# Stage borders of a two-layer vision tower: where a maximum is taken, what idle engines are given, and when weights and late tiles are handled

## The chip, the core and the metric

The kernel runs on one core of a Trainium2 chip. The core has five engines that run their own instruction queues and meet at semaphores: TensorE (PE in the rows; PEld is its weight load), VectorE (DVE), ScalarE (ACT), GpSimd (POOL) and SyncE (SP, which here only issues DMAs). The metric is the device time of one execution in microseconds, the median of several runs.

## The reference

64 images of 3 x 128 x 128 go through a patch embedding (64 tokens of width 256 per image), and then four residual blocks, each on a layer norm of h:

```python
h = tok(x)                        # patches @ W.T + b
h = h + attn0(layernorm(h))       # 16 heads, 4 kv groups, rope
h = h + ffn0(layernorm(h))        # act_qdq: scale = max(|x|)/32767 over the WHOLE tensor
h = h + attn1(layernorm(h))       # a global and a local attention, rms norms
h = h + ffn1(layernorm(h))        # top-2 of 32 prototypes, low-rank maps
```

In `ffn0`, `x`, `gate`, `up`, `gate * sigmoid(gate)` and their product are each rounded to 16 bits with one scale, which is the maximum over all tokens. So each of these steps must know a maximum over everything before it can start. The three FFN weights are rounded to 4 bits in blocks of 32.

## The kernel before

4096 tokens are 32 tiles of 128 tokens. The program is a row of blocks; at the end of a block all engines meet before the next begins. The order in each engine's queue is written out by hand: `over` runs a `step` for each tile, in which the parts of several tiles stand in a fixed order (software pipelining by "lags"), the first `peel` steps written out, the rest as a loop.

1. `patch_phase` (to 350.8 us): embedding and first attention. SyncE issues all first loads in the order patches, `w_patch`, patches, `b_patch`, `identity`, tables, three FFN weights (L292 to L299); TensorE waits once for weights, bias and identity (`w_patch_loaded`, 48, L308), and later patch tiles are loaded when their buffer's last product is done (L304). In the tail of the pipeline, step 35, `beside` (L394) has TensorE turn the FFN weights by 36 transposes into the four banks of `sc`, and ScalarE copies them out (`turn_weights`, L139). GpSimd raises variances to the power -0.5 and rounds the FFN weights.
2. `gate_up_phase` (to 540): `x` is rounded by its maximum, turned, and multiplied with the gate weights in 8 groups of 512 tokens, six chunks each; then the same with the up weights, beside sigmoid and gating. The maximum of x: VectorE reduces along the row (L1615), GpSimd's `partition_all_reduce` over the partitions (L1515), VectorE makes scale and inverse (L1617, L1619), and `quantise` (L1621) writes a group.
3. `mix_phase` (to 599): the product of gate and up, and its maximum.
4. `down_phase` (to 682): 26 tiles are rounded (VectorE, L1895), made whole (ScalarE, L1852), multiplied (TensorE, L1868) and added to h (VectorE, L1900). The last six tiles (`LATE_TILES`) are only rounded and made whole, after the loop (L1858), into `late_whole`; their products are made at the start of the next stage. ScalarE then loads its table (L1860), VectorE scales columns of a weight (L1939).
5. `layer_phase` (to the end): second attention and experts. TensorE begins with products of late tiles (L1137), one per step, and from step 2 on turns the normalised x (L1144) before each; VectorE's statistics (L1358) go to GpSimd (L1305 to L1309), back to VectorE (L1371), and on to TensorE.

## Time and profile before

| what | us |
|---|---|
| median of 3 runs | 1238.44 (1238.41 to 1239.97) |
| the profiled execution, its own time | 1239.6 |
| its span in the profile | 1237.6 |
| busy: TensorE / VectorE / ScalarE / GpSimd | 1091.7 / 996.4 / 682.5 / 327.6 |

The times of the rows count from the span's start. A timeline row has start, duration, engine, line, operation, output<-inputs, shapes and count (several instructions of a kind are merged); in brackets stands how long the engine had been idle before it, and what ended that wait. "issue" means that the engine waited for nothing that the profile shows. A busy share of a stage says little on the borders, where most engines are idle.

### The profile page before, as it was taken

Reading aid. Unit: us, or ns where it says so; the run is one execution under the profiler, and the core shown is the slowest. Engines: PE = TensorE matmul, PEld = TensorE weight load, DVE = VectorE, ACT = ScalarE, POOL = GpSimd, SP = SyncE. Lnnn points to the kernel's source line nnn. Section 1 sums busy time; section 2 is a strip of 40 time slices with the busy share of each in tenths; the row PEclk is TensorE's granted clock in tenths of the full one; section 3 lists DMA queues with packets and bytes.
Section 4 is the critical chain, followed back from the end, with each engine's and each line's share of the span. In section 5 each row is a group of like instructions: output and inputs, shape, how many; then the busy total and the mean of one; then the engine's idle time right before and its main releaser. Section 6 shows DMA issues by size and latency. Waiting matters only on the chain. (4 is left out here: it accounts for less than half of the span.)

```text
span 1237.6 us, 28760 instructions
## 1 busy us (share of the span) xinstructions
PE 1091.7 (88%) x8044; PEld 777.2 (63%) x8044; DVE 996.4 (81%) x3180; ACT 682.5 (55%) x1713; POOL 327.6 (26%) x1025
## 2 busy tenths in 40 slices
PE   5999999999769999920498899999999999899998
PEld 4777878888644444400486555555555555699997
DVE  4899999999637769989634489999999998777774
ACT  1344443443334359989233277877877777544442
POOL 0124434344100000000000243444444443433330
PEclk9999999999779999965699899999999999899999
DMA  5111111110000004666100010000000000000000
GB/s 203 39 41 51 38 38 38 44 45 13 1 1 1 0 34 174 209 196 203 64 0 0 1 43 0 0 0 1 2 2 0 0 0 1 1 27 30 25 25 31
DMA packets 23721, 50.19 MB, mean 41 GB/s; under 512 B 3536, under 2 KB 8688, under 8 KB 23664
## 3 DMA queue, kind: packets, MB, share of 16 engines
q1 hardware_dynamic: 23664, 49.51, 12.2%
q8 instruction: 26, 0.43, 0.1%
q14 instruction: 31, 0.25, 0.1%
HBM read 32.72 MB, written 16.78 MB: 40 GB/s over the span
## 5 line engine op out<-in xcount | busy, mean ns | idle before, releaser
L1868 PE MATMUL down_out<-ffn_down,x_all 128*128 128x256 f32 x312 | 71.1, 391 | 70.6 <-ACT x_all L1852 70.6
L1868 PEld LDWEIGHTS down_out<-ffn_down,x_all 128*128 128x128 f32 x312 | 60.2, 196 | 81.7 <-ACT x_all L1852 71.9
L337 PE MATMUL patch_hy<-patch_w_patch,patch_patches 128*128 128x256 f32 x384 | 98.0, 408 | 8.7 <-DMA identity<-in_identity 8.0
L1151 PE MATMUL layer_pj<-ffn_gate,layer_xT 128*128 128x384 f32 x256 | 100.3, 514 | 1.4 <-ACT layer_xT L1227 1.4
L466 ACT ACTIVATE patch_probs<-patch_probs 128x512 f32<-128x512 f32 x64 | 40.3, 630 | 97.9 <-DVE patch_probs L592 97.9
L337 PEld LDWEIGHTS patch_hy<-patch_w_patch,patch_patches 128*128 128x128 f32 x384 | 75.1, 202 | 24.2 <-DMA identity<-in_identity 8.0
L1532 PE MATMUL wide_prod<-x_all,ffn_gate 128*128 (+1 forms) x192 | 83.9, 594 | 0.0
L1532 PE MATMUL wide_prod<-x_all,ffn_up 128*128 (+1 forms) x192 | 82.6, 592 | 0.0
L1233 ACT ACTIVATE layer_probs<-layer_sc 128x512 f32<-128x512 f32 x128 | 69.5, 595 | 1.9 <-PE layer_sc L1173 0.4
L441 ACT COPY patch_v_diag<-patch_v_rows 64x32 f32<-64x32 f32 x128 | 27.8, 218 | 69.0 <-PE patch_ao L376 62.2
L376 PEld LDWEIGHTS patch_ao<-patch_v_diag,patch_probsT 128*128 128x128 f32 x512 | 63.7, 196 | 2.6 <-ACT patch_probsT L461 0.6
L1532 PEld LDWEIGHTS wide_prod<-x_all,ffn_up 128*128 128x128 f32 x192 | 36.5, 190 | 45.9 <-issue 44.5
L765 PE MATMUL layer_ao<-experts_xT,experts_b_maps 128*128 128x128 f32 x512 | 64.1, 280 | 0.0
L786 PE MATMUL layer_hy<-experts_a_maps,experts_lowT 128*128 128x256 f32 x256 | 63.8, 392 | 0.0
L1532 PEld LDWEIGHTS wide_prod<-x_all,ffn_gate 128*128 128x128 f32 x192 | 36.2, 192 | 42.7 <-issue 42.7
L1327 POOL TENSOR_TENSOR layer_sumsq<-layer_sumsq,layer_half_eps 128x20 f32<-128x20 f32 x64 | 18.4, 287 | 167.2 <-ACT layer_guess L1270 167.2
L376 PE MATMUL patch_ao<-patch_v_diag,patch_probsT 128*128 128x34 f32 x512 | 61.5, 276 | 0.3 <-ACT patch_probsT L461 0.3
L765 PEld LDWEIGHTS layer_ao<-experts_xT,experts_b_maps 128*128 128x128 f32 x512 | 61.4, 196 | 0.2
L1151 PEld LDWEIGHTS layer_pj<-ffn_gate,layer_xT 128*128 128x128 f32 x256 | 43.4, 189 | 26.4 <-ACT layer_xT L1227 2.1
L1569 ACT COPY gate<-wide_prod 128x512 f32 (+1 forms) x48 | 28.1, 585 | 53.8 <-PE wide_prod L1532 53.8
L1247 ACT COPY layer_v_diag<-layer_v_rows 64x32 f32<-64x32 f32 x256 | 54.7, 214 | 4.6
L1630 DVE TENSOR_REDUCE gate_peaks<-gate (+1 forms) x48 | 32.9, 685 | 28.3 <-ACT gate L1569 28.3
(257 smaller groups left out, 2981.5 us busy)
## 6 DMA issues: line engine op xcount, KB each, us to landing
patch_patches<-in_patches SPq DMA_DIRECT2D x32, 384.0 KB, 3.0
up_rows_dram<-wide_magic_x SPq DMA_DIRECT2D x48, 256.0 KB, 2.0
x_all<-up_rows_dram SPq DMA_DIRECT2D x24, 512.0 KB, 4.4
out<-experts_result SPq DMA_DIRECT2D x32, 128.0 KB, 1.7
patch_w_patch<-in_w_patch SPq DMA_DIRECT2D x1, 768.0 KB, 5.2
patch_ffn_raw<-in_ffn_gate SPq DMA_DIRECT2D x1, 768.0 KB, 6.6
patch_ffn_raw<-in_ffn_up SPq DMA_DIRECT2D x1, 768.0 KB, 8.0
patch_ffn_raw<-in_ffn_down SPq DMA_DIRECT2D x1, 768.0 KB, 9.4
```

The costliest lines, as they stand in the source:

```text
L337: mm = pe.matmul(hy[:, 0:D], patches[:, s, c], w_patch[:, c], start=c == 0, stop=c == PC - 1)
L376: mm = pe.matmul(ao[:, at:at + 2 * (HD + 1)], probsT[:, s, t, img * P:(img + 1) * P], v_diag[:, s, img, t % 2].rearrange("p g d -> p (g d) ...
L466: nc.scalar.activation(part, part, ACT.Exp, scale=scale).then_inc(exp_done, 1)
L765: mm = pe.matmul(first[:, cols], b_maps[:, c, cols], xT[:, r, c], start=c == 0, stop=c == KC - 1)
L786: mm = pe.matmul(yb[:, 0:D], lowT[:, s, c * P:(c + 1) * P], a_maps[:, c], start=False, stop=c == LOW // P - 1)
L1151: mm = pe.matmul(pj[:, 0:QKV], xT[:, s, c], w_qkv[late][:, c], start=c == 0, stop=c == KC - 1)
L1233: nc.scalar.activation(probs[:, s, 2 * rl:2 * rl + 2], sc[:, 2 * rl:2 * rl + 2, 0:2 * P], ACT.Exp, scale=scale).then_inc(exp_done, 1)
L1247: nc.scalar.copy(v_diag[par * SEQ:(par + 1) * SEQ, s, img, :, par * HD:(par + 1) * HD], v_rows[img * SEQ:(img + 1) * SEQ, r, par * 32:par ...
L1532: mm = pe.matmul(prod[:, oc], w[:, c, oc * P:(oc + 1) * P], x_all[:, bass.ds(g * TPG, TPG), c * P:(c + 1) * P], start=c == 0, stop=c == KC ...
L1569: nc.scalar.copy(gate[:, oc, bass.ds(g * GROUP, GROUP)], prod[:, oc]).then_inc(gate_kept, 1)
L1630: nc.vector.tensor_reduce(keep["gate_peaks"][:, oc, bass.ds(g, 1)], chunk, AX.X, ALU.max)
L1868: mm = pe.matmul(out[:, s, 0:D], whole[:, s, c], w_down[:, c], start=c == 0, stop=c == FC - 1)
```

## The change

Six edits. (1) At the start ScalarE issues the load of `w_patch` and loads its table at once; TensorE's first wait is for that load alone, and bias and identity have semaphores of their own. (2) The FFN weights are turned one third per tail step, after steps 34, 35 and 36, through the banks `xq` and `pj` in turn instead of the four of `sc`; TensorE waits for the copy of the group before the last. (3) The maximum of x over the partitions: TensorE turns the column of 128 row maxima into one row, VectorE reduces it to one number, and TensorE multiplies it with a row of ones, which puts it on every partition. GpSimd's all-reduce stays, but nobody waits for it. (4) `quantise` works in halves, and a group's first three gate chunks stand before the next group's transposes. (5) The six late tiles are rounded and made whole in steps 4 to 9 of the down stage; the peel is 10 instead of 4, the column scaling comes in step 9, and the table load is gone from there (the one at the start of the layer stage, L1223, stays). (6) In the down stage GpSimd does one unread power operation at the end of its work.

In GpSimd's queue, from the end of its work in the down stage to its first operation in the layer stage, before:

```order
L1844 MEMSET layer_pair_eps 128x1
L1845 MEMSET layer_rms_eps_act 128x1
L1805 UNCONDITIONAL_BRANCH
L1294 UNCONDITIONAL_BRANCH
L1305 ISA
L1305 TENSOR_TENSOR layer_small<-layer_mean_var,layer_pair_factor 128x2
```

and now:

```order
L1869 MEMSET layer_pair_eps 128x1
L1870 MEMSET layer_rms_eps_act 128x1
L1871 ISA
L1871 TENSOR_TENSOR down_pool_spare<-consts 128x1
L1827 UNCONDITIONAL_BRANCH
L1300 UNCONDITIONAL_BRANCH
L1311 TENSOR_TENSOR layer_small<-layer_mean_var,layer_pair_factor 128x2
```

The unnamed ISA row, which stood at the first tensor operation of the layer stage, stands now at the unread operation of the stage before.

In TensorE's queue, from the last mixing product of the patch stage (`patch_ao<-patch_v_diag`) to the first gate products, before:

```order
L376 MATMUL patch_ao<-patch_v_diag,patch_probsT 128x34 x8
L383 MATMUL patch_ao<-identity,patch_attn 128x128 x2
L391 MATMUL patch_hy<-patch_w_out,patch_aT 128x256 x2
L150 MATMUL patch_sc<-identity,patch_ffn_raw 128x128 x36
L207 UNCONDITIONAL_BRANCH
L1519 UNCONDITIONAL_BRANCH
L1527 MATMUL wide_turned<-identity,wide_magic_x 128x128 x16
L1532 MATMUL wide_prod<-x_all,ffn_gate 128x512 x12
```

and now, the patch stage's end, where after these rows five more groups of four follow in turn:

```order
L379 MATMUL patch_ao<-patch_v_diag,patch_probsT 128x34 x8
L150 MATMUL patch_xq<-identity,patch_ffn_raw 128x128 x4
L150 MATMUL patch_pj<-identity,patch_ffn_raw 128x128 x4
L150 MATMUL patch_xq<-identity,patch_ffn_raw 128x128 x4
L386 MATMUL patch_ao<-identity,patch_attn 128x128 x2
L394 MATMUL patch_hy<-patch_w_out,patch_aT 128x256 x2
L150 MATMUL patch_pj<-identity,patch_ffn_raw 128x128 x4
```

and the gate stage's start:

```order
L1527 UNCONDITIONAL_BRANCH
L1530 MATMUL wide_turned<-identity,wide_top 1x128
L1532 MATMUL wide_turned<-wide_sig 128x1
L1540 MATMUL wide_turned<-identity,wide_magic_x 128x128 x8
L1545 MATMUL wide_prod<-x_all,ffn_gate 128x512 x6
L1540 MATMUL wide_turned<-identity,wide_magic_x 128x128 x8
L1545 MATMUL wide_prod<-x_all,ffn_gate 128x512 x6
```

Three groups of weight transposes moved ahead of the last tile's attention transpose; the two small matmuls of the maximum are new; and the first gate products stand between the transposes of the first and the second group.

In VectorE's queue, the end of the down stage's loop and what follows, before:

```order
L68 COMPARE_AND_BRANCH
L1900 SCALAR_TENSOR_TENSOR h_all<-down_out,scales,h_all 128x256
L1895 TENSOR_SCALAR x_all<-gate,scales 128x768 x6
L1939 TENSOR_SCALAR ffn_gate<-down_kv,layer_w_norm_global 128x128 x2
L1805 UNCONDITIONAL_BRANCH
```

and now, one of the six steps before the loop (round, add, late round), the last of them, and the end:

```order
L1921 TENSOR_SCALAR x_all<-gate,scales 128x768
L1926 SCALAR_TENSOR_TENSOR h_all<-down_out,scales,h_all 128x256
L1965 TENSOR_SCALAR x_all<-gate,scales 128x768
...
L1947 TENSOR_SCALAR ffn_gate<-down_kv,layer_w_norm_global 128x128 x2
...
L68 COMPARE_AND_BRANCH
L1926 SCALAR_TENSOR_TENSOR h_all<-down_out,scales,h_all 128x256
L1827 UNCONDITIONAL_BRANCH
```

The six late roundings and the column scaling moved from behind the last addition into the steps before the loop. The diff, cut to its core:

```diff
@@ turn_weights, patch_phase
-            wait_for(eng, kept, n - 3)
+            wait_for(eng, kept, n - 1)
...
-                ins = nc.scalar.copy(to[:, ic, oc * P:(oc + 1) * P], turned[:, n % 4, b * P:(b + 1) * P])
+                ins = nc.scalar.copy(to[:, ic:ic + 2, oc * P:(oc + 1) * P],
+                                     turned[n % 2][:, b * P:(b + 2) * P].rearrange("p (i c) -> p i c", i=2))
...
-            sp.dma_start(w_patch[:], dram["w_patch"]).then_inc(w_patch_loaded, 16)
+            sp.dma_start(b_patch[:], dram["b_patch"]).then_inc(b_patch_loaded, 16)
             sp.dma_start(patches[:, 1], dram["patches"][1]).then_inc(patches_loaded[1], 16)
-            sp.dma_start(b_patch[:], dram["b_patch"]).then_inc(w_patch_loaded, 16)
-            sp.dma_start(identity[:], dram["identity"]).then_inc(w_patch_loaded, 16)
+            sp.dma_start(identity[:], dram["identity"]).then_inc(identity_loaded, 16)
...
-            pe.wait_ge(w_patch_loaded, 48)
+            pe.wait_ge(w_patch_loaded, 16)
...
-                if isinstance(t, int) and t == TILES + 3:
+                if isinstance(t, int) and t == TILES + 2:
                     pe.wait_ge(ffn_whole, 4 * (TILES - PEEL))
-                    pe.wait_ge(pt_ready, 2 * TILES)
-                    for k in range(3):
-                        turn_weights(nc, pe, keep, raw, k, sc, ffn_turned, ffn_kept)
+                    pe.wait_ge(rope_steps, ROPE * TILES)
+                    pe.wait_ge(qt_ready, TILES)
+                    pe.wait_ge(kd_ready, TILES)
+                if isinstance(t, int) and t >= TILES + 2:
+                    turn_weights(nc, pe, keep, raw, t - TILES - 2, (xq, pj), ffn_turned, ffn_kept)
...
         def _(act):
+            act.dma_start(w_patch[:], dram["w_patch"]).then_inc(w_patch_loaded, 16)
+            nc.scalar.preload_act_table_set("natural_log_exp_and_others")
             act.wait_ge(consts_ready, 5)
@@ gate_up_phase
-            nc.gpsimd.partition_all_reduce(top[:, 1:2], top[:, 0:1], P, MAX_ALL).then_inc(x_scale, 1)
+            nc.gpsimd.partition_all_reduce(top[:, 1:2], top[:, 0:1], P, MAX_ALL)
...
+            pe.wait_ge(x_scale, 1)
+            pe.transpose(turned[0:1, 0, 0:P], top[:, 0:1], keep["identity"][:, :]).then_inc(x_top_turned, 1)
+            pe.wait_ge(row_ready, 2)
+            pe.matmul(turned[:, 1, 0:1], row[0:1, 0:P], row[0:1, P:P + 1], start=True, stop=True).then_inc(x_top_spread, 1)
...
             def step(t, i, s, has, late):
+                if has(1):
+                    gate_group(t - 1, range(0, 3))
                 if has(0):
                     turn(t, s)
                 if has(1):
-                    gate_group(t - 1)
+                    gate_group(t - 1, range(3, FC))
...
+            nc.vector.memset(row[0:1, 0:P], 1.0).then_inc(row_ready, 1)
+            dve.wait_ge(x_top_turned, 1)
+            nc.vector.tensor_reduce(row[0:1, P:P + 1], turned[0:1, 0, 0:P], AX.X, ALU.max).then_inc(row_ready, 1)
+            dve.wait_ge(x_top_spread, 1)
+            nc.vector.tensor_scalar(sc[:, 0:1], turned[:, 1, 0:1], 1.0 / Q16, LEAST_SCALE, ALU.mult, ALU.max).then_inc(x_scale, 1)
...
             def quantise(g, s):
-                wait_for(dve, turned_done, 2 * (g - 1))
-                nc.vector.tensor_scalar(magic_x[:, s], x_all[:, bass.ds(g * TPG, TPG)].rearrange("p t d -> p (t d)"),
-                                        sc[:, 1:2], MAGIC, ALU.mult, ALU.add).then_inc(quant, 1)
+                for half in range(2):
+                    wait_for(dve, turned_done, 2 * (g - 2) + half + 1)
+                    nc.vector.tensor_scalar(magic_x[:, s, half * 512:(half + 1) * 512],
...
@@ down_phase
+            nc.gpsimd.tensor_tensor(pool_spare[:], keep["consts"][:, 3:4], keep["consts"][:, 0:1], ALU.pow)
...
-            over(act, step, (NOW,), 0, 4)
-            for n in range(LATE_TILES):
-                act.wait_ge(rounded, NOW + n + 1)
-                nc.scalar.activation(late_whole[:, n].rearrange("p c t -> p (c t)"), magic[:, n % 2].rearrange("p c t -> p (c t)"),
-                                     ACT.Copy, bias=-MAGIC).then_inc(whole_ready, 1)
-            nc.scalar.preload_act_table_set("natural_log_exp_and_others")
+                if isinstance(n, int) and FIRST_LATE <= n < PEEL:
+                    k = n - FIRST_LATE
+                    act.wait_ge(late_rounded, k + 1)
+                    rows = late_whole[:, k].rearrange("p c t -> p (c t)")
+                    nc.scalar.activation(rows, rows, ACT.Copy, bias=-MAGIC)
+
+            over(act, step, (NOW,), 0, PEEL)
...
+                if isinstance(t, int) and FIRST_LATE <= t < PEEL:
+                    k = t - FIRST_LATE
+                    nc.vector.tensor_scalar(late_whole[:, k], gate[:, :, (NOW + k) * TILE:(NOW + k + 1) * TILE], sc[:, 9:10], MAGIC,
+                                            ALU.mult, ALU.add).then_inc(late_rounded, 1)
+                if isinstance(t, int) and t == PEEL - 1:
+                    prepare(PEEL)
+
+            over(dve, step, (NOW,), 1, PEEL)
```

## Rows read from the trace of the kernel before

**Rows 1.** Busy time by stretch: stretch, its length, busy us (count), granted clock, DMA.

```profile
60.00:290.00 230.00, 220.44 (x1592) 184.04 (x1590) 214.72 (x624) 95.39 (x261) 88.22 (x226) 1.00 0.14 41
364.00:450.00 86.00, 86.00 (x238) 40.72 (x237) 62.96 (x100) 33.50 (x59) 0.00 (x0) 1.00 0.00 0
618.00:675.00 57.00, 57.00 (x264) 48.98 (x263) 21.93 (x42) 17.70 (x21) 0.00 (x0) 1.00 0.00 0
681.00:687.00 6.00, 4.58 (x11) 3.71 (x12) 0.60 (x4) 2.41 (x2) 0.00 (x0) 0.50 0.01 3
694.10:697.20 3.10, 3.10 (x7) 2.06 (x7) 2.66 (x10) 0.39 (x1) 1.11 (x4) 0.50 0.00 0
```

**Rows 2.** Timeline of the first 45 us.

```profile
1.19 0.42 SPq L293 DMA_DIRECT2D patch_w_patch<-in_w_patch  x1
...
7.98 4.48 PE L337 MATMUL patch_hy<-patch_w_patch,patch_patches 128*128 128x256 f32 x12 [7.98 <-DMA identity<-in_identity]
...
16.28 1.28 ACT L434 ACT_TABLE_LOAD   x1 [16.28 <-PE patch_xq L321]
...
19.45 2.75 PE L337 MATMUL patch_hy<-patch_w_patch,patch_patches 128*128 128x256 f32 x12
```

**Rows 3.** Timeline from 325 to 384 us, the border of patch and gate.

```profile
341.43 0.69 PE L383 MATMUL patch_ao<-identity,patch_attn 128*128 128x128 f32 x2 [0.88 <-DVE patch_attn L601]
...
344.44 4.76 PE L150 MATMUL patch_sc<-identity,patch_ffn_raw 128*128 128x128 f32 x36
...
348.58 2.19 ACT L158 COPY ffn_down<-patch_sc 128x128 f32<-128x128 f32 x12
351.08 0.19 DVE L1615 TENSOR_REDUCE wide_top<-x_peaks 128x1 f32<-128x32 f32 x1 [3.49 <-PEq L207]
357.00 0.38 POOL L1515 PARTITION_ALL_REDUCE wide_top<-wide_top  x1 [10.31 <-issue]
...
357.80 1.42 DVE L1624 TENSOR_SCALAR wide_magic_x<-x_all,scales 128x1024 f32<-128x1024 f32 x2
358.61 3.83 PE L1527 MATMUL wide_turned<-identity,wide_magic_x 128*128 128x128 f32 x16 [9.40 <-DVE wide_magic_x L1624]
```

**Rows 4.** Timeline of GpSimd, its second all-reduce.

```profile
452.95 0.37 POOL L1517 PARTITION_ALL_REDUCE wide_top<-wide_top  x1 [95.57 <-DVE wide_top L1650]
```

**Rows 5.** Chain of waits at the layer stage's entry: start, us, what.

```profile
683.11 6.96 issue
...
690.67 0.75 POOL layer_rstd L1309
```

**Rows 6.** Timeline of the same entry.

```profile
675.14 0.48 DVE L1900 SCALAR_TENSOR_TENSOR h_all<-down_out,scales,h_all 128x256 f32<-128x256 f32 x1 [2.00 <-PE down_out L1868]
...
680.84 1.28 ACT L1860 ACT_TABLE_LOAD   x1
...
682.42 5.16 PE L1137 MATMUL layer_ao<-ffn_down,x_all 128*128 128x256 f32 x12 [7.32 <-PEq L1805]
...
690.07 0.18 POOL L1305 TENSOR_TENSOR layer_small<-layer_mean_var,layer_pair_factor 128x2 f32<-128x2 f32 x1 [89.51 <-issue]
...
692.24 0.44 PE L1144 MATMUL layer_xq<-identity,layer_xn 128*128 128x128 f32 x2 [2.07 <-DVE x_all L1372]
```

**Rows 7.** DMA issues of the page: count, KB each, median us to landing.

```profile
patch_w_patch<-in_w_patch SPq DMA_DIRECT2D x1, 768.0 KB, 5.2
```

**Rows 8.** DMA issues between 12 and 14 us: the third patch tile.

```profile
patch_patches<-in_patches SPq DMA_DIRECT2D x1, 384.0 KB, 4.6
```

**Rows 9.** Timeline of the down stage, two tiles of its loop.

```profile
657.09 0.48 DVE L1900 SCALAR_TENSOR_TENSOR h_all<-down_out,scales,h_all 128x256 f32 x1 [1.59 <-PE down_out L1868]
657.58 0.62 DVE L1895 TENSOR_SCALAR x_all<-gate,scales 128x768 f32 x1
658.31 0.84 ACT L1852 ACTIVATE x_all<-x_all 128x768 f32<-128x768 f32 x1 [1.92 <-DVE x_all L1895]
...
662.28 0.48 DVE L1900 SCALAR_TENSOR_TENSOR h_all<-down_out,scales,h_all 128x256 f32 x1 [1.59 <-PE down_out L1868]
```

More of the change, by code:

```diff
@@ L146, in turn_weights @@
         if eng is nc.tensor:
-            wait_for(eng, kept, n - 3)
+            wait_for(eng, kept, n - 1)
             for b in range(4):
                 at = (4 * q + b) * P
-                mm = eng.transpose(turned[:, n % 4, b * P:(b + 1) * P], raw[:, k, at:at + P], keep["identity"][:, :])
+                mm = eng.transpose(turned[n % 2][:, b * P:(b + 1) * P], raw[:, k, at:at + P], keep["identity"][:, :])
             mm.then_inc(done, 1)
@@ L154, in turn_weights @@
         if name == "ffn_down":
-            for b in range(4):
+            for b in range(0, 4, 2):
                 oc, ic = divmod(4 * q + b, FC)
-                ins = nc.scalar.copy(to[:, ic, oc * P:(oc + 1) * P], turned[:, n % 4, b * P:(b + 1) * P])
+                ins = nc.scalar.copy(to[:, ic:ic + 2, oc * P:(oc + 1) * P],
+                                     turned[n % 2][:, b * P:(b + 2) * P].rearrange("p (i c) -> p i c", i=2))
         else:
             out = to[:, :, 2 * q * P:2 * (q + 1) * P].rearrange("p k (o c) -> p o k c", o=2)
-            ins = nc.scalar.copy(out, turned[:, n % 4].rearrange("p (o k c) -> p o k c", o=2, k=2))
+            ins = nc.scalar.copy(out, turned[n % 2][:, :].rearrange("p (o k c) -> p o k c", o=2, k=2))
         ins.then_inc(kept, 1)
@@ L316, in transpose_x @@
             def transpose_x(n, s):
+                if isinstance(n, int) and n == 0:
+                    pe.wait_ge(identity_loaded, 16)
                 wait_for(pe, xn_ready, n + 1)
@@ L468, in beside @@
             def beside(t):
-                if isinstance(t, int) and t == TILES + 3:
-                    for k in range(3):
-                        turn_weights(nc, act, keep, raw, k, sc, ffn_turned, ffn_kept)
+                if isinstance(t, int) and t >= TILES + 2:
+                    turn_weights(nc, act, keep, raw, t - TILES - 2, (xq, pj), ffn_turned, ffn_kept)
             def step(t, i, s, has, late):
@@ L1564, in keep_x, with keep_gate @@
                                          turned[:, half], ACT.Copy, bias=-MAGIC).then_inc(xq_ready, 1)
-            def keep_gate(g):
-                for oc in range(FC):
+            def keep_gate(g, ocs):
+                for oc in ocs:
                     wait_for(act, prod_done, FC * g + oc + 1)
@@ L1571, in step @@
             def step(t, i, s, has, late):
+                if has(1):
+                    keep_gate(t - 1, range(0, 3))
                 if has(0):
@@ L1825, in down_phase @@
         set_up, fused = sem("set_up"), sem("fused")
+        late_rounded = sem("late_rounded")
+        pool_spare = sb("pool_spare", [P, 1])
         block = ctx.enter_context(nc.Block())
@@ L1875, in step @@
                     mm.then_inc(fused, 1)
-            over(pe, step, (NOW,), 0, 4)
+            over(pe, step, (NOW,), 0, PEEL)
         @block.vector
@@ L1917, in prepare @@
                         nc.vector.tensor_scalar(w_qkv[1][:, c], w_qkv[1][:, c], w_norm[1][:, c:c + 1], None, ALU.mult)
-                else:
+                elif k == PEEL:
+                    dve.wait_ge(fused, 1)
+                    for c in range(KC):
+                        nc.vector.tensor_scalar(w_qkv[0][:, c, D:QKV], kv[:, c * P:(c + 1) * P], w_norm[0][:, c:c + 1], None, ALU.mult)
+                elif k == 3:
                     for row in range(2):
@@ L1932, in step @@
                     prepare(t)
-            over(dve, step, (NOW,), 1, 4)
-            for n in range(NOW, TILES):
-                round_out(n, n % 2)
-            dve.wait_ge(fused, 1)
-            for c in range(KC):
-                nc.vector.tensor_scalar(w_qkv[0][:, c, D:QKV], kv[:, c * P:(c + 1) * P], w_norm[0][:, c:c + 1], None, ALU.mult)
+                if isinstance(t, int) and FIRST_LATE <= t < PEEL:
[5 more added lines that the diff above has]
+            over(dve, step, (NOW,), 1, PEEL)
 PROTOS, RANK = 32, 16
```

20 lines of the change are left out of this document (12 added, 8 removed).

## The prediction

> **What bounds the kernel now.** I read the views in this order: the busy shares by stretch, to see which stages are full; the timeline at each stage border, because that is where nothing is full; then the chain of waits at the entry of the last stage. Inside the stages there is nothing to win for this change. In the patch loop TensorE is busy 220.44 of 230 us and VectorE 214.72, in the gate products TensorE 86 of 86, in the down products 57 of 57, all at a granted clock of 1.00 [rows 1]. So a start that comes earlier is passed on through each full stage to the end, and the question is what each border costs now and after.
>
> At the start TensorE waits until 7.98 us, and the wait that ends last is the identity's transfer [rows 2]. At the border between patch and gate, VectorE finishes its maximum at 351.08 + 0.19 = 351.27, but GpSimd begins its all-reduce at 357.00, 5.73 us later, and the row puts the end of that wait down to "issue", not to another engine [rows 3]. The same instruction at 452.95 has waited for VectorE alone [rows 4], so the 5.73 us belong to the first all-reduce after other work. At the entry of the layer stage the chain has 6.96 us of "issue" from 683.11 on [rows 5], until GpSimd's first tensor operation since those reductions [rows 6]. Both are waits of an idle engine for itself.
>
> **The change part by part.** All sums are made against the profiled execution: 1239.6 us, of which the span is 1237.6. The median of the runs is 1238.44, 1.2 us less, and that is taken off at the end.
>
> *Start.* The patch weights are issued at 1.19 and land 5.2 us later, at 6.4 [rows 2, 7]. TensorE will wait for them and the first patch tile alone, the identity comes under the transposes' own wait. If they land when they do now, the first product starts at 6.45: 1.5 us won. Bounds: nothing, if the second queue shares the transfer engines so that they land when the identity does now; 2.7 us, if being issued first brings them 1.2 us forward. The table load of 1.28 us at 16.28 stands before ScalarE's first copy [rows 2]; moved to the front it lies in ScalarE's idle time. Together 2.8 us until the first projection. The third patch tile is late next: its load is issued after the first product (7.98 + 4.48 = 12.46), takes 4.6 us [rows 2, 8] behind the FFN weights, and so lands at 17.1; its product stands at 19.45 now [rows 2] and so gains 2.2 us if that landing stays. I take 2.4, bounds 0.9 and 4.0.
>
> The Trainium skill (DMA: Bandwidth & Descriptors, "Issuing engines are not separate DMA queues") speaks against the second queue: DMAs of all issuing engines run on the same 16 DMA engines and interleave, so that only issue time is saved. By it the weights land hardly earlier, and the 1.5 us come from dropping the identity from the wait; no row here shows two load queues.
>
> *Weights turned sooner.* Now 36 transposes from 344.44 on and their copies end the stage at 348.58 + 2.19 = 350.77, 6.3 us after the last product's transposes give way [rows 3]. A third of them now stands ahead of the last tile's attention transpose (341.43), where TensorE idles 0.88 us. That third is worth 6.3 / 3 = 2.1 us at the end; it costs the last tile's chain its own 4.76 / 3 = 1.6 us, or with ScalarE's copies in front of that tile's copy up to 2.1, less the 0.88. Two banks instead of four make TensorE wait for each copy, but the copies set the pace already. Balance 2.1 - 1.6 + 0 to 0.88; I take 0.5, bounds -1 and +2.
>
> *Maximum of x over PE.* Removed from the path: 351.08 to 357.80, 6.72 us [rows 3]. In its place: the same reduction 0.19; a transpose of one column, by half of the pairs at 341.43 (0.69, half clock) and 692.24 (0.44) [rows 3, 6] 0.22 to 0.35; a reduction of 128 numbers on one partition, between the 0.19 for 32 elements and the 0.48 of an operation on 256 [rows 3, 9] 0.3; a matmul of one column, again 0.35; two operations on one column, each at most the 0.19 of the reduction; five hand-overs between engines of about 0.1 (657.58 + 0.62 to 658.31 is 0.11 [rows 9]). Sum 0.19 + 0.35 + 0.3 + 0.35 + 0.38 + 0.5 = 2.1: 4.6 won. Bounds 3.5 (every step half as long again) and 5.2. GpSimd still does its all-reduce, unread, beside the gate products; it is needed next at 452.95 [rows 4], 95 us later, which hides the 6 us. It keeps the change of kind away from there; without that cover those 6 us would stand before the up products' rounding.
>
> The Trainium skill (GPSIMD Engine Reference, section "Engine selection") speaks against this part too: it sends a reduction along the partitions to GpSimd. The reduction itself takes 0.38 us here [rows 3]; of the 5.73 us before it the rule does not speak. If the rule held as a whole this part would give nothing, and the sum would be 4.6 us smaller.
>
> *First gate products.* Rounding in halves lets the first transpose start half of 0.71 us (1.42 for two groups) earlier, and the second group's transposes, half of the 3.83 us of the sixteen at 358.61 [rows 3], go behind three chunks. Against it, those chunks begin while the clock may still be 0.5. I take 0.3, bounds -0.8 and +1.5. In the loop TensorE has the same work and was never waiting [rows 1].
>
> *Late tiles among the rest.* Now the last addition ends at 675.14 + 0.48 = 675.62; then come six roundings and conversions and a table load until 680.84 + 1.28 = 682.12, and TensorE starts the next stage at 682.42, 0.30 later [rows 6]. Afterwards it starts at 675.62 + 0.30 = 675.92: 6.5 us won. The work moves into tiles 4 to 9. There the chain from an addition to the next conversion becomes 0.48 + 0.62 (late) + 0.62 + 0.84 = 2.56, and 0.2 of hand-overs: 2.8 against a tile's 2.6 us (657.09 to 662.28 is two tiles [rows 9]). The overrun of 0.2 can be paid at each of six tiles: 1.2 us. On ScalarE two conversions per tile, 1.7 us, fit. I take 1.0, bounds 0 and 3.
>
> *Idle GpSimd and the clock at the layer entry.* From 682.42 to 692.24, TensorE's first transpose of that stage, are 9.8 us [rows 6]. Two late tiles stand in between: one at 5.16 us with the clock at 0.50 [rows 1, 6], which is 2.6 at full clock. With GpSimd's library switched beforehand, the wait from 683.11 falls to what its three small operations take (690.07 to 690.67 + 0.75 = 691.4 [rows 5, 6]), and two late tiles of 2.6 each are late next: 5.3 us. 4.5 won. TensorE then has no gap of 2.07 us before that transpose, after which the clock stood at 0.50 for 3.1 us of full work [rows 1, 6]: half of it, 1.5, is won. All this holds if an idle time of 0.8 us (675.1 to 675.9), against 7.32 now, leaves the clock up. Sum 6.0; bounds 3.0 (first late tile at half clock, the later dip too) and 6.5.
>
> **Sum.** 2.4 + 0.5 + 4.6 + 0.3 + 6.5 - 1.0 + 6.0 = 19.3 us. 1239.6 - 19.3 = 1220.3 for a profiled execution, 1219.1 for the median.
>
> **Rivals.** *The clock falls at the layer entry anyway.* For it: it fell to 0.50 after the gaps of 7.32 and 2.07 us [rows 1, 6]; against: 0.8 us is shorter. 2.6 to 3 us less won: 1222. *The change of kind is not moved.* If GpSimd needs 7 us at its first layer operation whatever it did before, TensorE's transpose comes at 675.92 + 0.7 + 6.96 + 2.2 = 685.8 instead of 692.24, so entry and late tiles together win 6.4 - 1 instead of 11.5: 1225. For it only that "issue" names no cause; against it, the 690.07 row comes right behind all-reduces, and the new order has the extra ISA row in the stage before. *More than forecast*, weights landing at 5.2 and the clock up through the x border: 1214. *Slower: the patch loop loses its clock.* The first product took 4.48 us for what takes 2.75 at 19.45 [rows 2]. The loop's start moves, and so do its short idle times. If the products ran so throughout, each tile would lose 1.7 less the 0.4 us that TensorE idles, 1.3 us; from 15 of the 28 tiles on, the whole gain is gone, and with 20 tiles the time is 1219 + 26 = 1245. Against it: clock 1.00 over 230 us with 9.6 us of idle time in it [rows 1].
>
> **How the numbers follow.** Forecast 0.62, clock at the entry 0.15, kind not moved 0.06, more than forecast 0.12, loop clock 0.05. The likeliest gives 1219.1. The sum of the worse bounds is 0.9 - 1 + 3.5 - 0.8 + 6.5 - 3 + 3 = 9.1, of the better ones 4 + 2 + 5.2 + 1.5 + 6.5 + 6.5 = 25.7, that is 1229 and 1213. Not all go one way at once, so 1213.5 to 1226.5 should hold eight in ten, the second and third case included. 0.2%, 2.5 us, is about what a measurement of this kernel can tell from no change. Only the loop-clock case reaches the slower side, and perhaps half of it ends within 0.2%: faster 0.94, same 0.02, slower 0.04.
>
> **What would show it.** Right: the first patch product at 6.0 to 6.8 us and no table load before ScalarE's first copy; between VectorE's maximum and its first rounding 1.7 to 2.6 us with GpSimd's all-reduce beside it; after the last addition in the down stage about 0.3 us to the late products, and GpSimd's first layer operation within 0.3 us of VectorE's statistics; the layer stage's first transpose about 5.5 us after the stage's start. Wrong: a GpSimd row ended by "issue" on the chain; gaps over 0.5 us on TensorE in down tiles 4 to 9; the attention transpose of the last patch tile more than 2 us later than its neighbours allow; a clock below 1.00 in the patch loop.

## The result

The changed kernel takes 1223.78 us (median of 4 runs, 1221.71 to 1225.70) against 1238.43 for the kernel before in the same rounds: ratio 0.9885, 95% interval 0.9868 to 0.9903. In a second measurement of five rounds the ratio was 0.9866 (0.9843 to 0.9889). The forecast was 1219.1, range 1213.5 to 1226.5: faster, as foretold, and inside the range, but 4.7 us above its centre. The profiled execution has a span of 1221.2 us, 16.4 less than before, where the prediction's sum was 19.3: that is 2.9 of the 4.7 us. The other 1.8 are the step from the profiled execution to the median, for which the prediction took off 1.2 us; here the median lies 0.6 above the profiled execution (1223.15).

### The profile page after: what moved, and what is told of

It is laid out like the page before. It is cut to its first block and busy times, and to the rows that moved or that the text cites. A ratio compares the mean times of both kernels' runs of the same rounds, so it can differ in the third digit from the quotient of the medians.

```text
span 1221.2 us, 28747 instructions
## 1 busy us (share of the span) xinstructions
PE 1092.7 (89%) x8047; PEld 776.4 (64%) x8047; DVE 997.0 (82%) x3190; ACT 681.1 (56%) x1706; POOL 327.2 (27%) x1026
```

## The profile after

Timeline of the start (start us, us, engine, line, operation, what ended the idle time before it), to be read beside [rows 2]:

```profile
0.73 0.40 ACTq L434 DMA_DIRECT2D patch_w_patch<-in_w_patch  x1
1.16 1.28 ACT L435 ACT_TABLE_LOAD   x1 [1.16 <-PEq L2109]
...
7.11 5.01 PE L340 MATMUL patch_hy<-patch_w_patch,patch_patches 128*128 128x256 f32 x12 [7.11 <-DMA patch_patches<-in_patches]
...
17.82 2.75 PE L340 MATMUL patch_hy<-patch_w_patch,patch_patches 128*128 128x256 f32 x12
```

The table load is at the front. The first product no longer waits for the identity, but now for the first patch tile, whose load was the first one issued. The two DMA issues of the first 1.1 us (count, KB each, us from issue to landing) show why:

```profile
patch_w_patch<-in_w_patch ACTq DMA_DIRECT2D x1, 768.0 KB, 6.1
patch_patches<-in_patches SPq DMA_DIRECT2D x1, 384.0 KB, 6.2
```

Before, the same first tile took 3.1 us, and the weights, issued behind it, 5.2. Timeline of the border between patch and gate, beside [rows 3]:

```profile
334.34 3.46 PE L379 MATMUL patch_ao<-patch_v_diag,patch_probsT 128*128 128x34 f32 x16
337.61 1.09 PE L150 MATMUL patch_xq<-identity,patch_ffn_raw 128*128 128x128 f32 x4
...
340.29 0.63 PE L386 MATMUL patch_ao<-identity,patch_attn 128*128 128x128 f32 x2
...
344.41 0.59 ACT L163 COPY ffn_up<-patch_pj 128x512 f32<-128x512 f32 x1 [3.02 <-PE patch_pj L150]
...
346.68 0.66 ACT L158 COPY ffn_down<-patch_xq 128x256 f32<-128x256 f32 x2
...
349.04 0.19 DVE L1632 TENSOR_REDUCE wide_top<-x_peaks 128x1 f32<-128x32 f32 x1 [2.58 <-PEq L208]
...
349.28 0.27 PE L1530 MATMUL wide_turned<-identity,wide_top 128*1 128x128 f32 x1 [1.23 <-DVE wide_top L1632]
349.59 0.28 DVE L1635 TENSOR_REDUCE wide_sig<-wide_turned 1x1 f32<-1x128 f32 x1 [0.23 <-PE wide_turned L1530]
349.92 0.38 PE L1532 MATMUL wide_turned<-wide_sig 1*128 1x1 f32 x2 [0.37 <-DVE wide_sig L1635]
...
350.73 1.67 DVE L1645 TENSOR_SCALAR wide_magic_x<-x_all,scales 128x512 f32<-128x512 f32 x4
...
353.10 6.97 PE L1545 MATMUL wide_prod<-x_all,ffn_gate 128*128 128x512 f32 x12 [0.74 <-ACT x_all L1578]
354.64 0.38 POOL L1523 PARTITION_ALL_REDUCE wide_top<-wide_top  x1 [9.09 <-issue]
```

From the maximum to the first rounding are 1.69 us, 6.72 before. GpSimd's all-reduce still comes 5.4 us after VectorE's end, and nothing waits for it. ScalarE's copies of the turned weights, before:

```profile
345.54 1.72 ACT L162 COPY ffn_gate<-patch_sc 128x512 f32<-128x512 f32 x3 [3.02 <-PE patch_sc L150]
347.15 1.59 ACT L162 COPY ffn_up<-patch_sc 128x512 f32<-128x512 f32 x3
```

Before, the three copies of the gate weight took 1.61 us (345.54 to 347.15) and those of the up weight 1.43 (to 348.58 [rows 3]). Now the gate weight's copies are gone from the end, but the up weight's take 2.27 us (344.41 to 346.68), at the pace of TensorE's transposes. The other side of the border is worse than it looks, too: twelve gate products take 6.97 us, and 24 of them take 10.46 further on. Two windows show what that is (stretch, length, busy us and count of PE, PEld, DVE, ACT, POOL, granted clock as a share of 2.4 GHz, DMA share, GB/s). The clock has two levels, 0.50 and 1.00, and a value between them is the mean of a stretch with both:

```profile
334.34:349.04 14.70, 12.95 (x59) 10.89 (x57) 4.29 (x16) 5.54 (x13) 1.48 (x4) 0.60 0.00 1
353.10:360.07 6.97, 6.97 (x14) 3.13 (x15) 2.16 (x4) 1.17 (x2) 0.38 (x1) 0.77 0.00 0
```

VectorE in the down stage, where late tiles are rounded (L1965) behind the additions (L1926), beside [rows 9]:

```profile
621.87 0.48 DVE L1926 SCALAR_TENSOR_TENSOR h_all<-down_out,scales,h_all 128x256 f32<-128x256 f32 x1 [1.05 <-PE down_out L1894]
622.27 0.61 DVE L1965 TENSOR_SCALAR x_all<-gate,scales 128x768 f32<-128x768 f32 x1
622.79 0.62 DVE L1921 TENSOR_SCALAR x_all<-gate,scales 128x768 f32<-128x768 f32 x1
624.85 0.48 DVE L1926 SCALAR_TENSOR_TENSOR h_all<-down_out,scales,h_all 128x256 f32<-128x256 f32 x1 [1.44 <-PE down_out L1894]
625.25 0.61 DVE L1965 TENSOR_SCALAR x_all<-gate,scales 128x768 f32<-128x768 f32 x1
625.77 0.60 DVE L1947 TENSOR_SCALAR ffn_gate<-down_kv,layer_w_norm_global 128x128 f32<-128x128 f32 x2
...
627.55 0.48 DVE L1926 SCALAR_TENSOR_TENSOR h_all<-down_out,scales,h_all 128x256 f32 x1 [0.64 <-PE down_out L1894]
...
630.99 0.48 DVE L1926 SCALAR_TENSOR_TENSOR h_all<-down_out,scales,h_all 128x256 f32 x1 [2.43 <-PE down_out L1894]
```

Additions follow each other by 2.98, 2.70 and 3.44 us; a tile's own pace is 2.6 [rows 9]. The 3.44 belong to the tile whose rounding stands behind the weight's scaling (L1947): TensorE waited 0.59 us for its conversion. Such a gap, in tiles 4 to 9, was one of the prediction's signs of being wrong; this is tile 10. The layer stage's entry, beside [rows 5, 6]:

```profile
670.01 0.48 DVE L1926 SCALAR_TENSOR_TENSOR h_all<-down_out,scales,h_all 128x256 f32<-128x256 f32 x1 [2.00 <-PE down_out L1894]
670.82 2.83 PE L1143 MATMUL layer_ao<-ffn_down,x_all 128*128 128x256 f32 x12 [0.85 <-PEq L1827]
671.57 0.20 POOL L1311 TENSOR_TENSOR layer_small<-layer_mean_var,layer_pair_factor 128x2 f32<-128x2 f32 x1 [68.99 <-DVE layer_mean_var L1368]
...
676.07 0.38 PE L1150 MATMUL layer_xq<-identity,layer_xn 128*128 128x128 f32 x2
```

GpSimd is ended by VectorE's statistics, no longer by "issue", and the first late product is at full clock (1.00 over its 2.83 us). The last place is one the prediction did not look at, the border between layers and experts, from the third-last output product to the first map product. The windows of before and of the changed kernel:

```profile
1059.31:1071.79 12.48, 7.99 (x62) 6.09 (x58) 9.41 (x51) 6.45 (x19) 5.79 (x18) 0.91 0.01 1
```

```profile
1040.66:1055.59 14.93, 10.44 (x61) 7.66 (x58) 9.40 (x51) 6.45 (x19) 5.79 (x18) 0.67 0.00 1
```

VectorE, ScalarE and GpSimd do the same work in both. TensorE does it at a clock of 0.67 instead of 0.91, and 2.45 us are lost. TensorE's waits ahead of the last two output products are the same in both as well (1.13 or 1.14, and 1.72 us); the two products take 1.10 us each before, 1.86 and 2.05 now. So the change did not make this loss, and the same code doesn't always have it. In the profiled execution of the second experiment below, whose code is the same here, the same stretch is:

```profile
1034.12:1046.51 12.39, 7.89 (x61) 6.08 (x58) 9.40 (x51) 6.45 (x19) 5.79 (x18) 0.91 0.00 1
```

Put together, each step's gain is the difference of two milestones in the two traces ("mixture" is the mixing product `patch_ao<-patch_v_diag`, "last" that of the last tile):

| step (milestone at its end) | before | after | gain | forecast |
|---|---|---|---|---|
| start (third patch product) | 19.45 | 17.82 | +1.63 | +2.4 |
| patch loop (last mixture) | 337.08 | 334.34 | +1.11 | 0 |
| weights turned sooner (maximum of x) | 351.08 | 349.04 | -0.70 | +0.5 |
| maximum over PE (first rounding) | 357.80 | 350.73 | +5.03 | +4.6 |
| gate and up products (maximum in the down stage) | 599.59 | 592.68 | -0.16 | +0.3 |
| late rounding (last addition) | 675.14 | 670.01 | -1.78 | -1.0 |
| late tiles gone (first late product) | 682.42 | 670.82 | +6.47 | +6.5 |
| entry and its clock (second transpose of x) | 698.81 | 680.90 | +6.31 | +6.0 |
| layers (third-last output product) | 1059.31 | 1040.66 | +0.74 | 0 |
| border to the experts (first map product) | 1071.79 | 1055.59 | -2.45 | 0 |

The rest to the end is +0.2; the sum is 16.4. Some of these terms belong to the change, others to the one execution that was profiled. In the profiled executions of the runs below that have the same code in a stretch, the maximum over PE takes 1.69 to 1.90 us and the entry (last addition to second transpose) 10.9, each time. But the patch loop takes 314.8 to 317.5 us (317.63 before, 316.52 in the changed kernel), the gate and up products 245.2 to 247.3 (245.02 before, 245.18), and the border to the experts 12.4 to 14.9.

## The experiments

Unless said otherwise each is the changed kernel with one edit. Executions of one program spread by 3 to 11 us, so a part of 1 to 2 us is read from milestones, and medians are compared only within one measurement.

**The weights behind the last tile again.**

```
-  if t >= TILES + 2: turn_weights(..., t - TILES - 2, (xq, pj), ...)
+  if t == TILES + 3:
+      for k in range(3): turn_weights(..., k, sc, ...)
```

> The changed kernel with one part undone: all 36 transposes of the FFN weights go behind the last patch tile again, into four banks, with twelve single copies of the down weights. Measure: start of the last tile's mixture (334.34 us in the changed kernel) to VectorE's maximum of x (349.04), 14.70 us; it was 14.00 before the change. Theory: a third of the transposes ahead of the last attention transpose costs more than it saves, because TensorE does them at half clock: 14.0 us again, every later row 0.7 us earlier, 1223.1 us. Rival, the prediction's own term of +0.5 us: 15.2 us, every later row 0.5 us later, 1224.3 us.

```profile
334.22 3.47 PE L378 MATMUL patch_ao<-patch_v_diag,patch_probsT 128*128 128x34 f32 x16
...
347.99 0.19 DVE L1630 TENSOR_REDUCE wide_top<-x_peaks 128x1 f32<-128x32 f32 x1 [3.26 <-PEq L207]
```

Measured: 13.77 us, 0.9 less than with the part. The time alone would not show it: median 1219.71, ratio to before 0.9869 (0.9848 to 0.9890), which overlaps the changed kernel's. But the stretch repeats: 14.7 to 14.8 us in six executions with the part, 13.8 and 13.6 in the two that turn the weights last and have no idle products. A seventh execution with the part, that of the next experiment, had its clock up at this border and took 11.01. So the theory holds, this part costs at half clock. The edit also takes back the two banks and the copies by pairs; their share is not separated (the waits for a bank that the rows show are 0.2 us each).

**The late rounding ahead of the addition.**

```
   round_out(t)
+  late_round(t - FIRST_LATE)      # and prepare(PEEL) at the last of them
   add(t - 1)
-  late_round(t - FIRST_LATE)
```

> The changed kernel with the late tiles' rounding (and the last scaling of the layer's weights) put between a step's own rounding and the addition, where VectorE idles 1.0 to 1.9 us, instead of behind the addition. Measure: VectorE's first down rounding (592.68) to the last addition (670.01), 77.33 us; 75.55 before the change. Theory: the chain addition, late rounding, next rounding, conversion is what lengthens the tiles; with the late rounding off it the stretch is 75.5 to 75.8 us and the time about 1222.1. Rival: ScalarE's second conversion of each tile (0.84 us) delays the next one and is what is paid; then the stretch stays at 77 us or more and the time at 1223.8.

```profile
613.97 0.48 DVE L1926 SCALAR_TENSOR_TENSOR h_all<-down_out,scales,h_all 128x256 f32<-128x256 f32 x1 [1.05 <-PE down_out L1894]
...
616.56 0.48 DVE L1926 SCALAR_TENSOR_TENSOR h_all<-down_out,scales,h_all 128x256 f32<-128x256 f32 x1 [1.05 <-PE down_out L1894]
...
619.15 0.48 DVE L1926 SCALAR_TENSOR_TENSOR h_all<-down_out,scales,h_all 128x256 f32<-128x256 f32 x1 [0.53 <-PE down_out L1894]
```

The additions follow by 2.59 us, so the late work is nearly free. From TensorE's first down product to the last addition are 72.46 us, 74.10 in the changed kernel and 72.32 before: 1.64 of the 1.78 us come back. (From the stage's maximum on, as in the expectation, it is 75.69 us, inside the 75.5 to 75.8.) The six profiled executions with the rounding ahead of the addition have 71.9 to 72.5 us, the seven with it behind 73.4 to 74.1; the changed kernel's own is the longest of these. ScalarE's second conversion is not what was paid: it is still there. The median, 1218.59, says less: the four executions went from 1213.7 to 1224.3. The profiled one had the last attention transpose of the patch stage at 337.21 instead of 340.29 and at 0.38 us instead of 0.63, that is at the higher clock, by no doing of this edit.

**No idle power operation on GpSimd.**

```
-  nc.gpsimd.tensor_tensor(pool_spare[:], ..., ALU.pow)
```

> The changed kernel without the one idle power operation of GpSimd in the down stage. Measure: last addition of the down stage (670.01) to the layer stage's first transpose (676.07), 6.06 us. Theory: GpSimd's first tensor operation of the layer stage then waits about 7 us for itself ('issue'), as it did before the change, so the stretch is 0.7 + 7 + 2.2 = 9.9 to 10.5 us, the clock falls in it, and the time is 1228 to 1229.5. Rival: the 7 us belonged to the late tiles' place or to the all-reduces just before and not to the change of kind; then the stretch stays at 6.1 and the time at 1223.8.

```profile
672.05 0.48 DVE L1925 SCALAR_TENSOR_TENSOR h_all<-down_out,scales,h_all 128x256 f32<-128x256 f32 x1 [2.00 <-PE down_out L1893]
...
679.56 0.19 POOL L1311 TENSOR_TENSOR layer_small<-layer_mean_var,layer_pair_factor 128x2 f32<-128x2 f32 x1 [83.19 <-issue]
...
681.74 0.69 PE L1150 MATMUL layer_xq<-identity,layer_xn 128*128 128x128 f32 x2 [3.46 <-DVE x_all L1378]
```

The "issue" is back, 6.0 us behind the statistics (673.37 + 0.18); the stretch is 9.69 us, not 6.06, and the transpose runs at half clock. By the second transpose (689.36) 6.4 us are lost; the ratio is 0.9919 (0.9900 to 0.9938). The size is a little under the forecast: 6.0 us of wait and not 7, and a median of 1225.64 (1224.88 to 1230.46), under the 1228 to 1229.5. The rival falls: the late tiles kept their place, and the memsets that GpSimd does behind the last all-reduce (L1862 to L1870) don't take the wait away; the one tensor operation does. The wait belongs to the change of kind. In the changed kernel it stands here, where nobody waits:

```profile
602.00 0.59 POOL L1871 TENSOR_TENSOR down_pool_spare<-consts 128x1 f32<-128x1 f32 x1 [8.35 <-issue]
```

**The maximum spread by GpSimd again.** The all-reduce signals `x_scale` and VectorE waits for it; the transpose and the product of one column are gone.

> The changed kernel with the maximum of x spread by GpSimd's all-reduce again; everything else as changed. Measure: VectorE's maximum of x (349.04) to its first rounding (350.73), 1.69 us. Theory: 6.7 us, as before the change, the wait on the row of GpSimd put down to 'issue' with 5.5 us or more behind VectorE's end; TensorE idles, its clock is low at the first transposes, and the time is 1228.8 to 1230. Rival: with the rest of the border earlier GpSimd's change of kind is partly hidden beside the weights' transposes; then the stretch is 2 to 5 us and the time 1225 to 1227.

```profile
350.48 0.19 DVE L1627 TENSOR_REDUCE wide_top<-x_peaks 128x1 f32<-128x32 f32 x1 [2.62 <-PEq L208]
356.03 0.38 POOL L1523 PARTITION_ALL_REDUCE wide_top<-wide_top  x1 [9.08 <-issue]
...
356.83 1.67 DVE L1637 TENSOR_SCALAR wide_magic_x<-x_all,scales 128x512 f32<-128x512 f32 x4
```

6.35 us against 1.69: this part is worth 4.7 us by itself, and the wait (5.4 us behind VectorE's end, 350.67 to 356.03) does not hide beside the weights. The ratio is 0.9918 (0.9886 to 0.9949), the median 1228.05 with executions from 1220.7 to 1228.2, so the part is read from the stretch.

**One load queue.**

```
-  act.dma_start(w_patch, ...)
   sp.dma_start(patches[0], ...)
+  sp.dma_start(w_patch, ...)
   sp.dma_start(b_patch, ...)
```

> The changed kernel with the patch weights loaded on SyncE's queue again, second behind the first patch tile; the waits for the weights alone, for the bias and for the identity stay apart, and the table load stays at the front. Measure: start of the first patch product (7.11 us with two queues, 7.98 before the change). Theory: the transfers of both queues share the 16 DMA engines, so what two queues give the weights they take from the first patch tile (5.8 us instead of 3.8); with one queue the first product starts at 6.5 to 7.1 us, no later than with two. Rival: the second queue is what brought the start forward; then it is 7.6 to 8.0 us here.

```profile
6.05 5.49 PE L341 MATMUL patch_hy<-patch_w_patch,patch_patches 128*128 128x256 f32 x12 [6.05 <-DMA patch_w_patch<-in_w_patch]
```

In this one execution (1223.07 us) one queue lets the first product start 1.06 us earlier than two; the weights take 4.8 us to land instead of 6.1, the first tile 3.1 instead of 6.2. What came forward at the start came from the shorter waits. Of the 1.06 us, 0.5 are left at the third product (17.32), since the first one takes 5.49 us instead of 5.01. The expectation's 5.8 and 3.8 us are medians over the first four tiles, not the first tile's.

**The clock.** The next four runs, the first of them the changed kernel itself, were measured side by side.

> The changed kernel itself, unaltered, as the reference for the runs beside it and to see how far its executions spread. Theory: executions of one program differ by where TensorE's granted clock falls at the stage borders (patch tail, entry of the gate products, border between layers and experts), each worth 1.5 to 4 us; the spread is 5 to 10 us, the ratio to the kernel before 0.986 to 0.990. Rival: the spread of 4 us seen so far is all there is, and comes from the transfers at the start.

Measured: 1221.83 us, 1220.29 to 1223.74: the ratio, 0.9866, is as expected, the spread of 3.5 us is not, it is the rival's. But the rival's cause is not seen: the first product starts at 7.14 us, 7.11 in the first measurement, while the clock differs by border: its first twelve gate products took 8.25 us instead of 6.97, and the border to the experts 13.66 instead of 14.93, at 0.76.

Idle products at the border to the experts:

```
   def output(n, s, late):
+      if n >= total - 2:
+          for c in range(5): pe.matmul(sc[:, 0, 0:P], identity, identity)
       wait_for(pe, at_ready, n + 1)
```

> The changed kernel with five idle 128x128 products on TensorE, into a bank that nothing reads any more, ahead of the wait before each of the last two output products of the layer stage. Measure: third-last output product (1040.66 us) to the experts' first map product (1055.59), 14.93 us; before the change 1059.31 to 1071.79, 12.48 us. Theory: the 2.4 us that the changed kernel lost there are the clock, 0.50 from about 1045 on; with TensorE kept busy the stretch is 11.6 to 12.5 us and the median 2 to 2.5 us below the changed kernel. Rival: the idle products only delay the real ones, or the clock falls whatever TensorE does there: 15 us or more and no gain.

```profile
1040.21:1051.92 11.71, 9.54 (x82) 7.72 (x78) 9.21 (x50) 6.17 (x18) 5.79 (x18) 1.00 0.00 1
```

Clock 1.00 and 11.71 us, 2 to 3.2 less than in the two executions of the changed kernel. The median is 3.66 below the changed kernel (1218.17 against 1221.83), more than forecast, but the intervals of the two ratios overlap (0.9820 to 0.9872 and 0.9843 to 0.9889). So the loss there is the clock, and filling TensorE's waits prevents it: all five profiled executions of kernels with these idle products have 11.7 us. Without them the same code takes 12.4 to 14.9, so the code alone does not settle when the clock falls.

The two mends together (weights last, late rounding first):

> The changed kernel with the two mends together: weights turned behind the last tile in four banks (down weights still copied by pairs), and the late rounding ahead of the addition. Theory: 0.9 us and 1.7 us add up, 2.6 us below the changed kernel in the median, and by rows: mixture of the last tile to the maximum of x 13.8 us or less, first down product to the last addition 72.4 us. Rival: what comes earlier at the patch tail is lost again at the entry of the gate products through a lower clock; then only 1.7 us remain.

Measured 1217.96, 3.87 below the changed kernel, with overlapping intervals (0.9816 to 0.9865 against 0.9843 to 0.9889). By rows: last mixture to maximum 13.59 us (14.76 in the changed kernel's execution beside it), first down product to last addition 72.15 (73.46). The gains add up to 2.5 us, as forecast.

The same with idle products in TensorE's waits at the patch tail and around the maximum of x as well:

> As the run before it, and idle 128x128 products on TensorE in its waits at the patch tail (last two tiles), around the maximum of x, and at the border between layers and experts. Theory: the clock stays at 1.00 through these borders: last mixture to the maximum of x 10.5 to 11.5 us in place of 13.8, first gate products (12 of them) about 5.3 us in place of 7.0, border to the experts 12 us; together 6 to 8 us below the same kernel without the idle products, and a spread of its executions under 3 us. Rival: the idle products stand in the way of short hand-overs (each 0.22 us, at full clock) and give back 1 to 2 us, or the clock falls in spite of them; then it ends within 2 us of the kernel without them.

```profile
331.36:341.69 10.33, 8.77 (x72) 8.12 (x71) 4.30 (x17) 5.07 (x13) 1.48 (x4) 1.00 0.00 0
346.48:351.90 5.42, 5.42 (x14) 2.50 (x15) 2.16 (x4) 1.17 (x2) 0.38 (x1) 1.00 0.01 3
1030.22:1041.93 11.71, 9.55 (x81) 7.72 (x78) 9.20 (x50) 6.17 (x18) 5.80 (x18) 1.00 0.01 2
```

1209.36 us, 8.6 below the same kernel without idle products and 12.5 below the changed kernel; ratio to before 0.9771 (0.9747 to 0.9795). The two intervals do not overlap (0.9816 to 0.9865 without idle products). The spread, 4.5 us, stayed above the 3 that were expected. A small part of the rival is true: from the maximum to the first rounding are 2.42 us here, 1.69 without idle products. Of the kernels measured in more than one execution this one has the lowest ratio.

**The gate order, at full clock.** The fastest kernel with the eight transposes of the second group ahead of the first gate products again (`turn(t)`, then `gate_group(t - 1, range(0, FC))`).

> The fastest kernel so far (late rounding ahead of the addition, weights turned last, idle products at three borders) with the gate order undone: the second group's eight transposes stand ahead of the first gate products again, on TensorE and ScalarE. Its clock is 1.00 through this border, so the order can be read by itself. Measure: first rounding (344.11 us there) to the first down product (587.72), 243.6 us, and first rounding to the first gate product (346.48), 2.37 us. Theory, the term of 0.3 us: behind three chunks the transposes cost nothing; ahead of them the first gate product starts 0.9 to 2 us later and 0.3 to 1 us of it remains at the down products. Rival: TensorE waits there for ScalarE's conversion anyway and does the transposes in that wait; then the stretch stays within 0.2 us of 243.6.

```profile
343.03 1.67 DVE L1662 TENSOR_SCALAR wide_magic_x<-x_all,scales 128x512 f32<-128x512 f32 x4
...
346.04 10.47 PE L1564 MATMUL wide_prod<-x_all,ffn_gate 128*128 128x512 f32 x24
```

Measured in one execution (1207.27 us): the first gate product 3.01 us behind the first rounding, 0.64 later, the first down product at 586.31: 243.28 us, 0.3 less than with the change's order. That is small but repeats: 243.61 and 243.60 us in the two profiled executions with the change's order, 243.28 and, in the next experiment, 243.30 without it. TensorE did the transposes in its wait for ScalarE's conversion, as the rival says, and a little is even won. Halving the rounding was kept, so its share is not separated.

**Everything at the start.** One queue, gate order undone, ten idle products ahead of the first patch product:

> The kernel with idle products at three borders, and with what the last two runs spoke for: patch weights second on SyncE's queue, gate order undone, and ten idle 128x128 products on TensorE between the constants (1.6 us) and the weights' landing (6.0 us). Measure: first patch product, 5.49 us long on one queue at half clock. Theory: the clock is up when the weights land, the product takes 2.8 to 3.5 us, the first tile's second product starts near 9.5 us instead of 12.2; with 0.3 us of the gate order the median is 2 to 3.5 us below the kernel beside it. Rival: the third patch tile's load, behind the FFN weights, binds then (it starts at 17.3 us now whatever the first does): under 1 us below.

```profile
6.06 2.86 PE L345 MATMUL patch_hy<-patch_w_patch,patch_patches 128*128 128x256 f32 x12
9.60 2.83 PE L345 MATMUL patch_hy<-patch_w_patch,patch_patches 128*128 128x256 f32 x12 [0.69 <-DVE h_all L564]
...
17.03 2.86 PE L345 MATMUL patch_hy<-patch_w_patch,patch_patches 128*128 128x256 f32 x12 [2.24 <-DMA patch_patches<-in_patches]
```

Behind the idle products the first product takes 2.86 us, 5.49 without them, and the rival is right: the third tile's load ends the wait at 17.03. The median is 1210.22 against 1207.42 for the fastest kernel run beside it (ratios 0.9777 and 0.9745, intervals overlapping), so nothing is won. Its profiled execution was ahead at the last addition (657.53 against 660.65); where its other executions lost time again stays open. The repeat of the fastest kernel, expected at 0.975 to 0.979, came out at 0.9745 (0.9719 to 0.9771), just below; its rival, 0.982 or more on another chip, is out.

## Why the prediction was right, and where it was not

- **Maximum of x, late tiles, entry: right.** The three large terms, 17.1 us of the sum, came out at 17.8. The mechanism (GpSimd waits for itself when its kind of work changes) was read from "issue" on the chain and one row without it [rows 3 to 5]; removing one operation brought the wait back. The rivals "clock falls at the entry" and "kind change not moved" are out: the late product took 2.83 us, and GpSimd was 0.07 us behind the statistics (671.32 + 0.18 to 671.57). The Trainium skill (GPSIMD Engine Reference, "Engine selection") would leave the reduction on GpSimd; here the measurement decides against it, 1.69 us by TensorE and VectorE against 6.35.
- **Weights turned sooner: the wrong sign.** The step that failed is "worth 6.3 / 3 = 2.1 us at the end": the end won only 0.9 (attention transpose to maximum, 9.65 us before, 8.75 now). The third that left were copies of 1.61 us, and what stayed came slower, because TensorE's clock was 0.50 until 346 us and its transposes now set the pace of the copies (2.27 us for 1.43), where the prediction had the copies set it. The cost in front, 1.6 us, came out as taken, but by luck: the price, a third of 4.76 us, is mostly one of full clock (0.50 for the first 1.1 us, then 0.90 and 1.00), while the three groups took 0.89 us each at half clock, and the idle 0.88 us, which the chosen value had not counted, made up for it.
- **Late rounding: right mechanism, size off.** The chain of addition, two roundings and conversion was taken to overrun the tile by 0.2 us. The rows show 0 to 0.4, and 0.85 where the weight's scaling also stands behind an addition, which the prediction had not priced. 1.78 us in this execution instead of 1.0, and 1.1 to 1.2 in four others (73.4 to 73.6 us against 72.32 before).
- **First gate products: a cover missed.** The transposes were taken to be in the way; they fill a wait, and at full clock the new order by itself costs 0.3 us, where order and halved rounding together were to win 0.3.
- **Start.** "If they land when they do now" failed: the weights landed 0.4 us later than 6.4, the first tile, which had 3.1 us before, took 6.2, and the first product started at 7.11 and not at 6.0 to 6.8. The table load's 1.28 us came in full. The Trainium skill (DMA: Bandwidth & Descriptors, "Issuing engines are not separate DMA queues") had it right, and the trace agrees: the second queue brought neither load forward.
- **The missing term, and luck.** The prediction said that a start that comes earlier is passed on through each full stage to the end. At the border to the experts, which it left out, TensorE is not full, and its last two output products ran at half clock, where in the profiled execution of before both ran at full clock: 2.45 us. The patch loop and the layers gave 1.85 us that no step had. Both change from one execution to the next, so that they nearly cancel here is luck, and part of why the time lies inside the range. The loop's own clock was 0.99 (60 to 290 us), which by the letter was a sign of being wrong; the loop still took 1.11 us less.

## What to carry to other kernels

An "issue" wait in front of an engine's first operation of another kind can be moved: give the engine one operation of the new kind where nobody waits for it. Look for the granted clock at every stage border, also those that a change does not touch, and price an operation by rows at the clock it will meet. Idle products in TensorE's waits were worth more here (8.6 us of 1218) than any single edit, and rounding put into a wait cost 0.1 us where the same rounding behind an addition cost 1.1 to 1.8. And before a gain or loss of 1 to 2 us is put down to an edit, look at the same stretch in other executions of the same code: here the clock alone moved one border by 2.5 us.

## What the hardware showed that was not expected

- A second load queue made the first tile's load slower (3.1 to 6.2 us) and won nothing over one queue in a better order.
- The first product takes 4.2 to 5.5 us when TensorE was idle until then and 2.86 behind ten idle products. The granted clock reads 1.00 over it in every trace, also where it takes 5.49, so no row shows the level there; that it is the clock is argued from the durations.
- The clock rose during dense transposes: at 0.50 from 334 to 346 us, at 0.99 from 346 on, after an output product and twelve transposes that followed each other without a gap from 341.44.
- The clock falls at the same place in some executions of the same code and not in others: at the patch tail the mixing products took 2.48 or 3.46 us, and at the border to the experts the same work took 12.4 to 14.9 us.
- GpSimd pays at each change between tensor operations and the all-reduce: 5.4 us of "issue" behind VectorE's maximum in front of the all-reduce (the row's 9.09 also hold the wait for that maximum), 8.35 in front of the idle power operation, 6.0 in front of the first layer operation when that is left out.
